# A ViT tower kernel: every third piece of a word table summed on TensorE

### What does this kernel compute?

```python
wte = ...                                  # (50257, 192) fp32, 38.6 MB
avg_wte = jnp.mean(wte, axis=0)            # (192,)
...
Vv = xn[:, None, :, :] - avg_wte[None, None, None, :]
out = jnp.einsum('bhst,bhte->bhse', attn, Vv)
```

### Which lines change?

Pieces 2, 5, 8, ... (9 of 28; those in the third buffer) are added by PE straight from `stream`, by seven fp32 matmuls of 384 columns each, where DVE made one long reduction and PE one matmul of 192 columns. DVE passes over those pieces. SP's load into the third buffer waits for PE's sum (`w_pe`) in place of DVE's. The two halves of the accumulator are added by one more DVE instruction at the end, and POOL waits for that.

```diff
+BY_PE = WCHUNKS // 3
+BY_DVE = WCHUNKS - BY_PE
+def of_pe(k):
+    return k % 3 == 2
+def dve_sums(k):
+    return 2 * (k // 3) + min(k % 3, 2)
...
             def load_wte(k):
-                if k >= 3:
-                    sp.wait_ge(w_red, k - 2)
+                if k >= 3 and of_pe(k):
+                    sp.wait_ge(w_pe, k // 3)
+                elif k >= 3:
+                    sp.wait_ge(w_red, dve_sums(k - 3) + 1)
...
             def wte_sum(k):
-                pe.wait_ge(w_red, k + 1)
-                pe.matmul(pSTG[0:R, 0:E], ones32[:], wpart[:, k % 2, :], start=(k == 0), stop=False).then_inc(w_sum, 1)
+                if of_pe(k):
+                    pe.wait_ge(w_in[k % 3], 16 * (k // 3 + 1))
+                    for n in range(WROWS // 2):
+                        mm = pe.matmul(pSTG[0:R, 0:2 * E], ones32[:], stream[:, k % 3, 2 * E * n:2 * E * n + 2 * E], start=False, stop=False,
+                                       skip_group_check=True)
+                    mm.then_inc(w_pe, 1)
+                else:
+                    n = dve_sums(k)
+                    pe.wait_ge(w_red, n + 1)
+                    pe.matmul(pSTG[0:R, 0:E], ones32[:], wpart[:, n % 2, :], start=(n == 0), stop=False, skip_group_check=True).then_inc(w_sum, 1)
...
             def wte_rows():
                 k = wte_next[0]
-                if k < WCHUNKS:
+                if k < WCHUNKS and not of_pe(k):
+                    n = dve_sums(k)
                     ve.wait_ge(w_in[k % 3], 16 * (k // 3 + 1))
-                    if k >= 2:
-                        ve.wait_ge(w_sum, k - 1)
-                    ve.tensor_reduce(wpart[:, k % 2, :], stream[:, k % 3, :].rearrange("p (r e) -> p e r", e=E), AX.X, ALU.add).then_inc(w_red, 1)
-                    wte_next[0] += 1
+                    if n >= 2:
+                        ve.wait_ge(w_sum, n - 1)
+                    ve.tensor_reduce(wpart[:, n % 2, :], stream[:, k % 3, :].rearrange("p (r e) -> p e r", e=E), AX.X, ALU.add).then_inc(w_red, 1)
+                wte_next[0] += 1
...
+            ve.wait_ge(pt_act, 2 + 8 + 3 * PAIRS + 1)
+            ve.scalar_tensor_tensor(out=avg[:], in0=pSTG[0:R, E:2 * E], scalar=1.0 / VOCAB, in1=avg[:],
+                                    op0=ALU.mult, op1=ALU.add).then_inc(avg_done, 1)
```

More of the change, by code:

```diff
@@ L198, in build @@
         w_sum = sem("w_sum")
+        w_pe = sem("w_pe")
+        avg_done = sem("avg_done")
         raw_in = sem("raw_in")
@@ L411, in _ @@
                     load_x(At(0, 1))
-            sp.wait_ge(w_red, WCHUNKS - 2)
+            sp.wait_ge(w_red, dve_sums(WCHUNKS - 3) + 1)
             sp.dma_start(stream[0:WREST, WCHUNKS % 3, 0:E], wte[WCHUNKS * WROWS * 128:VOCAB, :]).then_inc(w_in[WCHUNKS % 3], 16)
@@ L551, in _ @@
             pe.wait_ge(w_in[WCHUNKS % 3], 16 * (WCHUNKS // 3 + 1))
-            pe.matmul(pSTG[0:R, 0:E], ones32[0:WREST, :], stream[0:WREST, WCHUNKS % 3, 0:E], start=False, stop=True).then_inc(w_sum, 1)
+            pe.matmul(pSTG[0:R, 0:E], ones32[0:WREST, :], stream[0:WREST, WCHUNKS % 3, 0:E], start=False, stop=True, skip_group_check=True).then_inc(w_sum, 1)
             def tok(at, s):
@@ L797, in _ @@
                 align(At(0, 1), n)
-            sc.wait_ge(w_sum, WCHUNKS + 1)
+            sc.wait_ge(w_sum, BY_DVE + 1)
             sc.activation(avg[:], pSTG[0:R, 0:E], ACT.Copy, scale=1.0 / VOCAB).then_inc(pt_act, 1)
@@ L1249, in _ @@
             po.wait_ge(pt_dve, 1)
-            po.wait_ge(pt_act, 2 + 8 + 3 * PAIRS + 1)
+            po.wait_ge(avg_done, 1)
             def step(at, nxt, main, prev, prev2):
```

### What does the profiler show before the change?

The page is one execution under the profiler, slowest core; times in us unless marked ns, Lnnn a source line. Parts: engine busy times, 40 slices in busy tenths (PEclk is TensorE's granted clock), DMA queues, the critical chain, the costliest instruction groups (busy, mean ns, idle before and its releaser), DMA issues.

```text
span 3991.8 us, 113926 instructions
## 1 busy us (share of the span) xinstructions
PE 3544.0 (89%) x34868; PEld 3031.0 (76%) x34868; DVE 2963.2 (74%) x10928; ACT 2710.0 (68%) x8224; POOL 2224.6 (56%) x4063
## 2 busy tenths in 40 slices
PE   2289999999999999999999999999979999999994
PEld 1188888888888888888888888889856666666663
DVE  6879989898888888888888889889944444444431
ACT  1188888788788788788788778788735545555552
POOL 0046656555556556556556556556646656566664
PEclk9999999999999999999999999999989999999997
DMA  7871211211211211211111211111023333333335
GB/s 231 274 240 35 51 35 37 49 35 36 49 35 39 46 35 36 49 35 41 45 35 38 47 35 43 42 35 39 11 49 60 62 59 60 58 63 60 59 55 122
DMA packets 209003, 245.98 MB, mean 62 GB/s; under 512 B 37897, under 2 KB 188346, under 8 KB 204666
## 3 DMA queue, kind: packets, MB, share of 16 engines
q1 hardware_dynamic: 155258, 195.48, 18.1%
q0 software_dynamic: 53248, 43.84, 7.8%
HBM read 161.21 MB, written 87.61 MB: 62 GB/s over the span
## 4 chain that ended last, share of the span: by engine, by line
PE 35%; DVE 28%; issue 19%; POOL 11%; ACT 3%; SPq 1%; DVEq 1%; DMA 1%; POOLq 1%; ACTq 0%
PE banks L626 7%; POOL SUM L1347 7%; PE banks L582 6%; DVE PT L990 4%; PE banks L564 4%; PE banks L518 4%; DVE L L982 3%; PE banks L721 3%; DVE banks L968 3%; PE banks L590 3%; DVE L L979 3%; PE banks L610 2%; PE banks L603 2%; DVE OT L1152 2%; DVE wpart L931 2%
## 5 line engine op out<-in xcount | busy, mean ns | idle before, releaser
L1260 POOL TENSOR_SCALAR P<-P,rinv,nreg 98x98 f32<-98x98 f32 (+1 forms) x1536 | 795.6, 527 | 846.6 <-DVE rinv L1007 841.2
L1347 POOL DMA_INDIRECT SUM<-stream,desti x320 | 523.6, 1636 | 352.5 <-issue 337.7
L626 PE MATMUL banks<-wo,OT 128*98 128x192 f16 x6912 | 655.8, 251 | 26.6 <-DVE OT L1152 25.5
L828 ACT ACTIVATE P<-banks,nm 98x98 f32<-98x98 f32 (+1 forms) x1536 | 570.4, 377 | 143.7 <-DVE nm L968 140.5
L582 PE MATMUL banks<-XT,L 128*98 128x98 f16 (+1 forms) x7680 | 655.5, 234 | 1.7 <-DVE L L982 1.7
L626 PEld LDWEIGHTS banks<-wo,OT 128*98 128x98 f16 x6912 | 600.3, 127 | 49.6 <-DVE OT L1152 46.3
L809 ACT ACTIVATE L<-xT,q 128x196 f16<-128x196 f32 x1536 | 617.7, 452 | 9.3
L518 PE MATMUL banks<-zT,w13t 128*128 128x490 f16 x2560 | 574.9, 372 | 19.9 <-DVE w2t L953 11.5
L564 PE MATMUL banks<-wtok,X 96*98 96x192 f32 x2048 | 551.6, 379 | 0.7 <-DVE hbuf L1051 0.7
L582 PEld LDWEIGHTS banks<-XT,L 128*98 128x98 f16 x7680 | 540.1, 130 | 3.3 <-DVE L L982 2.3
L1172 DVE TENSOR_TENSOR raw<-banks,raw 128x490 f32<-128x490 f32 x256 | 171.1, 668 | 483.3 <-ACT raw L869 477.1
(11 more groups left out here) (191 smaller groups left out, 6580.0 us busy)
## 6 DMA issues: line engine op xcount, KB each, us to landing
X<-x SPq DMA_DIRECT2D x384, 189.0 KB, 3.9
stream<-L_attn_wte SPq DMA_DIRECT2D x28, 1344.0 KB, 5.9
BUF<-empty SPq DMA_DIRECT2D x64, 375.2 KB
rows<-BUF SPq DMA_DIRECT2D x64, 375.2 KB
SUM<-hout SPq DMA_DIRECT2D x64, 147.0 KB
out<-SUM SPq DMA_DIRECT2D x8, 1176.0 KB, 17.8
r<-L_ffn_w SPq DMA_DIRECT2D x64, 96.0 KB
SUM<-stream,desti POOLq DMA_INDIRECT x320, 3.4
```

What stands on the lines that cost most here:

```text
L626: mm = pe.matmul(o, OT[:, p, op, k, R * half:R * half + R], wo[:, wp, 3 * q + k, :], start=(q == 0 and half == 0 and k == 0 and (op, wp) = ...
L828: sc.activation(P[:, h % 4, cols], banks[0:R, h % 2, cols], ACT.Exp, bias=nm[:, h % 2, half:half + 1], scale=-1.0, accum_out=sums[:, h % 4 ...
L1260: po.tensor_scalar(P[:, h % 4, cols], P[:, h % 4, cols], rinv[:, h % 4, half:half + 1], nreg[:, half:half + 1], ALU.mult, ALU.mult).then_i ...
L1347: po.indirect_dma_start(SUM, bass.IndirectOffsetOnAxis(ap=desti[:, pc, m, :], axis=0), yout[:, pc, m, :], None, bounds_check=N + CHUNK - 1 ...
```

### How fast was the old version?

| | |
|---|---|
| time, median of 3 (range) | 3954.23 us (3953.89 to 3974.33) |
| profiled execution: its own time, its span | 3993.67 us, 3991.8 us |
| granted TensorE clock of the profiled execution, mean | 0.965 |
| busy PE, DVE, ACT, POOL | 89%, 74%, 68%, 56% of the span |
| DVE busy, 40 to 60 us, 80 to 100 us, 160 to 180 us | 16.40, 18.85, 19.56 us |
| PE busy in the same three stretches | 8.37, 4.06, 4.96 us |
| DMA in the same three stretches | 180, 251, 270 GB/s |

### What was expected?

The prediction took DVE to pace the prelude before, and in-order loads waiting for PE's sums after. Losses of 16 to 24 us in two rounds, about 4, about 5 and 1 were put at 27 us: 3980 us, range 3960 to 4000.

### Did it help?

New time over old: 0.9939, so faster.

| | before | changed |
|---|---|---|
| median (8 runs each) | 3962.54 us | 3938.22 us |
| range | 3950.33 to 3974.33 | 3928.36 to 3948.49 |
| profiled execution: its own time, its span | 3993.67, 3991.8 us | 3948.49, 3946.7 us |

The ratio is 0.9939, with a 95% interval from 0.9917 to 0.9961: 24 us faster, where 3980 us had been forecast against the 3954 us then known. The profiled execution of the kernel before lies above all of its unprofiled runs, so the pair of traces shows a larger difference (45 us) than the medians.

The account below looks back on a forecast made before the run.

Parts of the forecast that it names:

- Only the prelude changes: Opening step: only the stage ahead of the first image changes, and a microsecond on this path is one at the end.
- Two rounds of six pieces: Prelude: six pieces are three units; sums and loads take turns instead of overlapping, so two such stretches lose 16 to 24 us.
- the W_o blocks and the first unit: Prelude: loss of about 4 us, counted apart from the repeated six-piece stretches.
- the tail and the added instruction: Prelude: the tail loses about 5 us and the one added instruction 1 us.
- A sum on TensorE: Prelude, a piece added by PE: seven matmuls of 384 columns, estimated at 6 us, on an engine with room.
- A round: Prelude, six pieces from PE's sum of piece 8 to that of piece 14: 41 to 45 us, against 33 before.
- The reason given: Prelude: SP issues loads in order; the third buffer's load waits for PE's late sum and holds two loads behind it.
- The strongest way to the other side: Prelude: loads land early, DVE stays the bound, some 25 of 42 us saved, 3929 us; over 0.5% faster had chance 0.07.

### Why was the prediction wrong?

**The main cause of the outcome is not in the word table.** The attention stage ran faster because the change made VectorE's program 17 instructions shorter ahead of the attention loop. In the kernel before, VectorE paused for 0.29 us between the two halves of one maximum, at the same place of each iteration and with no wait in the program, and TensorE's clock fell to 1.2 GHz in 23 places between 300 and 2800 us; in the changed kernel the pause is gone, and the clock falls in 5. On the chip of these runs the kernel before took 3975.1 us. Putting 17 memsets of an unused tile at the head of VectorE's program in the changed kernel, with nothing else undone, gave 4008.1 us, 33 us slower than that; shifting the loop in the kernel before by 239 such memsets, with no piece of the table moved, gave 3910.4; shifting it by 256 gave 3974.4. The Trainium skill ("Advanced Engine Details and Errata", section ISA Cache) gives cache lines of 256 instructions; the runs agree in so far as a shift of 256 changed nothing.

**"Only the prelude changes" is the step that failed.** The prediction took the attention stage as untouched, since none of its instructions was. In the two traces that stage took 2744 us before and 2672 us after the change. Counted by iterations of two images: one with a fall of the clock takes some 3.4 to 3.7 us more than one without; 22 of 27 such iterations had one before and 4 after, which makes some 61 us, and each iteration without one takes 0.4 us less, 27 x 0.4 = 11 us, together the 72 us measured. In the medians the stage must have given some 52 us (24 gained at the end and 27.6 lost in the prelude), so the profiled run of the kernel before was a long one.

**The prelude itself was forecast rightly.** 27 us more were predicted; the first image's sum with the bias started at 225.9 us in place of 198.3, 27.6 us later. By terms the match is in part luck: those named add up to 26 to 34 us, and 27 was written. Two rounds of six pieces were to lose 16 to 24 us together and lost 20.3; the W_o blocks and the first unit were put at about 4 us, and 1.1 us were lost ahead of the rounds; the tail and the added instruction were put at 6 and took 6.2. A sum on TensorE was put at 6 us and took 6.0 to 7.6. A round was put at 41 to 45 us, and took 47.3 and then 42.4; the first also holds a load of image data, and in the kernel before that round took 36.4 us and not the 33 that were assumed. The reason given held as well: SyncE issues the loads in order, and waited 144 us in all for TensorE's sums, at times with a load behind it whose buffer VectorE had emptied (once from 90.0 to 97.5 us). With only the order of the loads changed, the first image started 23.2 us earlier. With VectorE's loop at its old place, the whole change cost 33 us, near to the 27 foreseen.

**The strongest way to the other side was a wrong one too.** It named 3929 us, 9 us from the median, by loads that land early enough for VectorE to stay the bound. That did not come about: VectorE idled 10 to 12 us ahead of four of its eight units. A number that fits is no evidence for its mechanism.

**What stays open.** That the pause and the falls come and go together, with the place of VectorE's loop, is shown by seven kernels: three with the pause had 19 to 23 falls, four without it 2 to 8. Only two places of the loop were tried. How a pause of 0.3 us on VectorE leads to a fall of TensorE's clock at the head of the next iteration is not. TensorE is idle for 1.9 to 2.5 us there in both kernels, and both have iterations with and without a fall. That the pause belongs to a fetch of instructions is likely, and not shown. The traces list the packets of instructions that are loaded: one of 8 KB starts 0.9 to 1.2 us behind this place in each of 29 iterations of the three kernels with the pause, and 4.2 to 4.6 us behind it in the four without. So a load of instructions moves with the shift of VectorE's program; but it starts after the pause is over, and what VectorE waits for in these 0.3 us is not seen.

### What carries over to other kernels?

A change ahead of a long loop shifts the loop within its engine's program, and that alone was worth 64 us of 3975 here (239 against 256 memsets ahead of it); before a gain or a loss is put down to a mechanism, compare the stages that the change does not touch, and pad the engine's program back to its old length. In a queue that issues in order, a load that waits for a late consumer holds back all that stand behind it (here the order was worth 23 us), so a piece given to another engine belongs in the issue order where that engine frees its buffer.

### What did the runs show of the hardware?

Seventeen one-column memsets in idle time, at the head of VectorE's program, made the kernel 75 us slower (4008.1 us against the 3933.4 of the changed kernel with idle transposes on TensorE, on the same chip).

In the kernel before, falls of TensorE's clock followed each other at the loop's own pace: from 1123.6 to 1891.7 us each of ten iterations held one, and their loop heads stood 85.1 to 85.5 us apart.

In these profiles the clock column can't be trusted ahead of the first change of the clock that is recorded. It shows 1.00 for the whole prelude of the kernel before, where the first record stands at 195.8 us, but the same two matmuls of the table's last 81 rows took 527 ns each there and 325 in the changed kernel. The tile `stream`, before and then changed (duration ns min/median/max):

```profile
L552 PE MATMUL banks<-stream,ones x2: 527/527/527, 189.0 to 189.4; 81*98 81x192 f32 x2
```

```profile
L576 PE MATMUL banks<-stream,ones x2: 323/325/327, 216.7 to 216.8; 81*98 81x192 f32 x2
```

In the changed kernel, where changes are recorded from 49.8 us on, two matmuls of `wpart` take 1.49 us at 84.28, with 0.50 granted, and 0.81 us at 188.26, with 1.00; in the kernel before two take 1.49 throughout. By these durations TensorE was at its lower level (1.2 GHz) before the first image, and 0.53 us for a matmul of 192 columns, the row that the prediction took its 6 us from, is a duration at that level.
